# Attention B: six PSUM banks for cosines and numerators and one for half angles, in place of five and two, with PE's order to match

## The edit

The ring grows to six banks, so that no unit wraps, and both banks of a unit wait for the unit three back. The half angles have one bank, so that a part waits for ACT's log of the part before. PE's order changes: three parts used to be issued ahead of the first pair and three more in each pair, now one ahead and three in each, with part 3p+1 ahead of the pair's third cosine unit and the products behind part 3p+2. ACT's, DVE's and POOL's order stays.

```diff
-RING = 5
+RING = 6
...
-                psX = [ps(f"ab_psX{i}", [P, BANK], ctx=ctx) for i in range(2)]
+                psX = ps("ab_psX", [P, BANK], ctx=ctx)
...
                             for a in range(2):
-                                back = 3 - a
+                                back = RING // 2
                                 out = psC[:, bank_of(this, a), :]
                                 if this >= back:
 
                                     pe.wait_ge(c_taken, this - back + 1)
...
-                            if head > 0 or k > 1:
-                                pe.wait_ge(part_logged, head * n_bank_parts + k - 1)
-                            nc.tensor.matmul(psX[k % 2][:], per_right[:], f[:, i, c:c + BANK], start=True, stop=False)
-                            nc.tensor.matmul(psX[k % 2][:], minus_one[:], neg8[:, i, c:c + BANK], start=False,
+                            if head > 0 or k > 0:
+                                pe.wait_ge(part_logged, head * n_bank_parts + k)
+                            nc.tensor.matmul(psX[:], per_right[:], f[:, i, c:c + BANK], start=True, stop=False)
+                            nc.tensor.matmul(psX[:], minus_one[:], neg8[:, i, c:c + BANK], start=False,
                                              stop=True).then_inc(part_ready, 1)
...
                             for p in range(PAIRS):
                                 numerators(h, p)
-                            for k in range(3):
-                                minus_half_angle(h, k)
+                            minus_half_angle(h, 0)
                             next_cosines(0, [0, 1])
                             for p in range(PAIRS):
+                                minus_half_angle(h, 3 * p + 1)
+                                next_cosines(p, [2])
+                                minus_half_angle(h, 3 * p + 2)
+                                products(h, p)
                                 minus_half_angle(h, 3 * p + 3)
-                                products(h, p)
-                                minus_half_angle(h, 3 * p + 4)
-                                next_cosines(p, [2])
-                                minus_half_angle(h, 3 * p + 5)
                                 next_cosines(p, [3])
                                 next_cosines(p + 1, [0, 1])
...
-                            nc.scalar.activation(f[:, i, c:c + BANK], psX[k % 2][:], ACT.Ln, bias=1.0,
+                            nc.scalar.activation(f[:, i, c:c + BANK], psX[:], ACT.Ln, bias=1.0,
```

## The computation

```python
q, k = _l2norm(to_heads(q)), _l2norm(to_heads(k))
v = to_heads(v)
cos = einsum('bhsd,bhtd->bhst', q, k)
g_dist = arccos(clip(cos, -1.0 + EPS, 1.0 - EPS))
attn_score = (1.0 + g_dist) ** -3.2
n_r, n_c = sum(attn_score, -1), sum(attn_score, -2)
k_tilde = attn_score / n_r[..., :, None] / n_c[..., None, :]
probs = k_tilde / maximum(sum(k_tilde, -1, keepdims=True), 1e-12)
out = einsum('bhst,bhtd->bhsd', probs, v)
```

## Baseline

| | |
|---|---|
| median of 3 runs | 2981.58 us (2978.09 to 2988.79) |
| profiled execution | 2979.41 us, span 2977.7 us |
| spans of the 8 cores | 2943.4 to 2977.7 us |
| PE busy | 2177.6 us, 73% |
| DVE busy | 2564.4 us, 86% |
| ACT busy | 2363.5 us, 79% |
| POOL busy | 932.5 us, 31% |
| L1469, clips: DVE, 614 instructions for 512 units | 597.7 us |
| L1485, numerators: DVE, 615 instructions for 512 units | 590.8 us |
| L1375, cosine matmuls of one form: PE, 1024 | 406.0 us, mean 435 ns |

### Its profile

The page is one execution under the profiler, slowest core; times in us unless marked ns, Lnnn a source line. Parts: engine busy times, 40 slices in busy tenths (PEclk is TensorE's granted clock), DMA queues, the critical chain, the costliest instruction groups (busy, mean ns, idle before and its releaser), DMA issues. The chain is left out here.

```text
span 2977.7 us, 29352 instructions; the slowest of 8 cores (2943.4 to 2977.7 us)
## 1 busy us (share of the span) xinstructions
PE 2177.6 (73%) x10269; PEld 765.8 (26%) x10276; DVE 2564.4 (86%) x3506; ACT 2363.5 (79%) x2048; POOL 932.5 (31%) x546
## 2 busy tenths in 40 slices
PE   5899998899727667676676766768667686676746
PEld 3222222444401222222222222222222222122213
DVE  3889887455659999999999999999999999999943
ACT  1467776300339899999999999999999999999991
POOL 1122223100100427254271543615336253362500
PEclk8689999778957788888788887888878888788887
DMA  2000000100120000000000000000000000000001
GB/s 87 16 15 17 18 15 10 45 1 0 46 60 9 2 11 1 11 7 5 11 1 11 1 11 11 1 11 0 11 11 1 11 1 11 11 1 1 1 1 41
DMA packets 28114, 39.67 MB, mean 13 GB/s; under 512 B 5824, under 2 KB 22976, under 8 KB 27968
## 3 DMA queue, kind: packets, MB, share of 16 engines
q1 hardware_dynamic: 27968, 37.79, 4.6%
HBM read 27.62 MB, written 9.96 MB: 13 GB/s over the span
## 5 line engine op out<-in xcount | busy, mean ns | idle before, releaser
L1553 POOL TENSOR_TENSOR ab_f<-ab_f 128x3072 f32<-128x3072 f32 (+2 forms) x150 | 794.8, 5307 | 1177.3 <-DVE ab_neg L1475 1177.3
L1469 DVE TENSOR_SCALAR ab_f<-ab_psC 128x1024 f32<-128x1024 f32 (+1 forms) x614 | 597.7, 1034 | 33.3 <-PE ab_psC L1375 17.3
L1485 DVE TENSOR_TENSOR ab_f<-ab_psC,ab_f 128x1024 f32<-128x1024 f32 (+1 forms) x615 | 590.8, 1035 | 5.0 <-PE ab_psC L1379 3.3
L1404 PE MATMUL ab_psX<-ab_f,ab_per_right 128*128 128x512 f32 x640 | 364.1, 652 | 290.7 <-ACT ab_f L1583 290.2
L1375 PE MATMUL ab_psC<-ab_qs,ab_ks 97*128 97x512 bf16 (+1 forms) x1024 | 406.0, 435 | 176.4 <-DVE ab_f L1469 106.9
L1375 PE MATMUL ab_psC<-X 97*128 97x512 bf16 (+1 forms) x1024 | 397.7, 425 | 134.0 <-DVE ab_f L1469 99.5
L1592 ACT ACTIVATE ab_f<-ab_f 128x2048 f32<-128x2048 f32 x256 | 491.8, 1921 | 1.0
L1569 ACT ACTIVATE ab_f<-ab_f 128x4096 f32<-128x4096 f32 x128 | 454.8, 3608 | 23.1 <-POOL ab_f L1553 22.3
L1601 ACT ACTIVATE ab_f<-ab_f 128x4096 f32<-128x4096 f32 x128 | 450.7, 3603 | 1.0 <-DVE ab_f L1485 0.9
L1379 PE MATMUL ab_psC<-ab_neg,ab_two 128*128 128x512 fp8e4 x1024 | 409.8, 400 | 0.0
L589 ACT ACTIVATE aa_pt<-aa_ps 128x512 f32<-128x512 f32 (+3 forms) x640 | 302.0, 541 | 120.6 <-PE aa_ps L616 117.7
(11 more groups left out here) (185 smaller groups left out, 2018.2 us busy)
## 6 DMA issues: line engine op xcount, KB each, us to landing
f_ew<-in_expert_w SPq DMA_DIRECT2D x4, 1024.0 KB
aa_q<-parts_a_q SPq DMA_DIRECT2D x32, 96.0 KB
aa_k<-parts_a_k SPq DMA_DIRECT2D x32, 96.0 KB
parts_b_q<-pb_part SPq DMA_DIRECT2D x24, 128.0 KB
parts_b_k<-pb_part SPq DMA_DIRECT2D x24, 128.0 KB
X<-in_x SPq DMA_DIRECT2D x4, 512.0 KB, 7.8
parts_a_q<-pa_part SPq DMA_DIRECT2D x24, 64.0 KB, 2.0
parts_a_k<-pa_part SPq DMA_DIRECT2D x24, 64.0 KB, 2.0
```

What stands on the lines that cost most here:

```text
L1404: nc.tensor.matmul(psX[k % 2][:], per_right[:], f[:, i, c:c + BANK], start=True, stop=False)
L1469: last = nc.vector.tensor_scalar(place_of(n)[:, a:b, :], cosine, CLIP, -CLIP, ALU.min, ALU.max)
L1485: last = nc.vector.tensor_tensor(place_of(n)[:, a:b, :], numerator, place_of(n)[:, a:b, :], ALU.mult)
L1553: nc.gpsimd.tensor_tensor(cols, cols, cols, ALU.mult).then_inc(squared, 1)
```

## Expected

The prediction took DVE to pace attention B before the change, and a loop through DVE, PE and ACT after it. Its terms summed as 2982 + 270 - 12 + 27 = 3267 us; it predicted 3268 us, range 3215 to 3335 us.

## On the chip

The kernel now needs 8.4% more time.

| | before | after |
|---|---|---|
| median of 10 runs each | 2986.65 us | 3237.28 us |
| span of the profiled execution, slowest core | 2977.7 us | 3253.5 us |
| DVE busy | 2564.4 us | 2528.9 us |
| ACT busy | 2363.5 us | 2379.9 us |
| mean granted clock of PE, dies 0 and 1 | 0.844, 0.842 | 0.816, 0.822 |

The ratio of the times is 1.0836, with a 95% interval of 1.0806 to 1.0865: the kernel became some 250 us slower.

What follows compares the result with a forecast made beforehand.

Steps and rivals of the forecast that it cites:

- The loop: Attention B, each pair: scaling, three clips, cosine unit, part 3p+1, log, Exp, scaling close a loop of 10.8 us, not 7.5.
- scaling to the first clip: Attention B, first stretch of the pair's loop: from DVE's scaling to its first clip, 2.95 us.
- the log until the Exp: Attention B, ACT's stretch of the pair's loop: the log of part 3p+1, 0.60 us.
- Where the part had stood: PE's order in attention B before the change: part 3p+1 was issued more than a pair ahead.
- The first pair, without a sign pass: First pair of each head in attention B: pays about 1.6 us, against 3.3 us for each of five other pairs.
- PE's clock: Attention B: PE idles in gaps, so matmuls run slower; 0.3 us more in each of 90 loops, 27 us.
- DVE's 12 us come off: DVE in attention B: 205 extra split instructions at 0.06 us disappear with six banks, 12 us less.
- The sum: Whole kernel: 2982 + 270 - 12 + 27 = 3267 us; slower had chance 0.95.
- The other side: Attention B: parts still arrive ahead of ACT's logs, the loop stays open, 2970 us; chance of faster 0.03.

## Review

### Why the prediction was right, and which of its terms were off

**The cause.** The change is slower because it moved one half-angle part per pair behind PE's cosine units of the next head. PE issues in order; those units wait for banks that three of DVE's clips free; the clips wait for the products, these for the scaled values, these for ACT's Exp, and the Exp for the log of that very part. (A half-angle part is what PE forms in one PSUM bank for ACT to log; a clip is DVE's clipping of one cosine unit from the ring of banks into SBUF.) A stretch that DVE paced at 7.53 us a pair became a loop of 10.35 us in which every engine waits in turn. With two parts per pair moved ahead of the clips, and every bank as the change has it, the kernel took 2975.98 us instead of 3237.28 us (ratio to before 1.0076 instead of 1.0836). Moving the part so that two or four clips lay ahead of it, instead of three, made the shortest pair 9.21 or 11.47 us instead of 10.34. With both half-angle banks kept and only PE's order changed so that the loop closes, the kernel took 3498.22 us (ratio 1.1777), so the loss does not need the single bank.

**The loop: right, and nearly to size.** I had summed it to 10.8 us from single durations of the trace before; measured were 10.35. The terms, in us:

```
                                     forecast   measured
scaling to the first clip              2.95       2.58
three clips                            3.46       3.54
a cosine unit                          0.5        0.44
the part until its log starts          1.27       1.28
the log until the Exp                  0.60       0.49
Exp until the next scaling             2.06       2.02
```

The term mis-sized most is the first: it holds DVE's sign pass over the pair before, 2.66 us where I read it and 2.29 us in the loop, because at the slower pace POOL is done before the pass starts (last section). The log was taken with its whole 0.60 us, but the Exp starts 0.49 us after the log's start.

**Where the part had stood: misread, without effect on the sum.** The forecast said that part 3p+1 used to be issued more than a pair ahead. It was issued in the pair before, right behind its products, and stood there 1.92 us before its log and done some 0.6 us before it. In the kernel before, on core 6:

```profile
1384.73 1.13 PE L1404 MATMUL ab_psX<-ab_f,ab_per_right 128*128 128x512 f32 x2
...
1386.65 0.59 ACT L1583 ACTIVATE ab_f<-ab_psX 128x512 f32<-128x512 f32 x1
```

The slack was small. What counted was that no cosine unit that waits for a clip of the pair just scaled stood ahead of the part.

**The first pair, without a sign pass: the size right, the reason at best in part.** The forecast was a shorter round of the same loop, 1.6 us more; measured were 9.19 against 7.59 us. But with both parts moved ahead of the clips, where nothing of that loop is left, the first step was still 9.09 us. So nearly all of these 24 us in 15 heads come without the loop, too, and the agreement is largely luck. The traces point to the single half-angle bank, for which ACT waits 0.76 us before a head's second log and not at all with two banks; that was not tried by itself.

**PE's clock: right on average, and a guess.** I put 0.3 us on each loop because four matmuls had taken some 0.54 us each after a gap (the granted clock is 0.50 there, 1.2 GHz); the 0.3 itself was worked out from no row. The mean of the five full loops was 10.65 us on core 3, 0.3 above the shortest, and 10.58 to 10.89 us over the cores. It is not spread evenly, since some two thirds of the loops stay within 0.1 us of the shortest at their place in the head and the others lose more (11.80 us at a mean granted clock of 0.86).

**DVE's 12 us come off: only half of it.** The split instructions were indeed worth 13 us (590.4 + 585.1 us for all units against 597.7 + 590.8). But those in the clips were in steps where DVE now waits for ACT anyway. Only the rest of the head, from its eighth scaling to the next head's first, got shorter, by 0.4 us, 6 us in 15 heads.

**The sum.** Forecast were some 19 us a head, 285 us in all; measured were 17.1 us a head, 256 us, from the times between scalings on core 3 (17.4 us a head over all cores), and 250 us between the medians. The last head, which the forecast left out because no next one follows, took 8 us more as well, and is in no term.

**The other side.** Had the loop not closed, the forecast was about 2970 us, 12 us under the time before. With the parts moved ahead of the clips the kernel came to 2976 us, but the kernel before took 2947.4 us in the runs beside it, so it is still the slower one, by 0.3 to 1.2%. By the traces a head stays 1.5 us longer, 22 us in 15 heads, chiefly in its first step, and the last head 9 us, 31 us in all. So even in this order without the loop, six ring banks with one half-angle bank did not pay, though DVE's split instructions were gone. That the single bank is the reason is read from the traces and not tried by itself.

### What to carry to other kernels

When an order of issue changes on an in-order engine, follow each moved instruction through what now stands ahead of it, and on through every wait until you come back to it or to the start of the stretch: if you come back within one iteration, and the sum of that round is longer than the busiest engine's work in it, that sum is the new pace (10.35 us here, where no engine had more than 7.3 us of work). A ring of buffers makes such a path invisible in the code, since the wait hangs on a distance ("three units back") and not on a name; count which producer of the previous iteration it means. One part placed ahead of a wait instead of behind it took the kernel from 3237.28 to 3070.4 us, while the split instructions that the change was about cost DVE 13 us. And a change that acts in one stage is better measured inside it, from one repeated instruction to the next, when the stages ahead differ between cores by more than the effect sought.

### What the runs showed of the hardware

**DVE's sign pass depends on POOL.** The same instruction (128x4096 float32 to uint8, SBUF to SBUF) took 2.66 us in the kernel before and 2.29 us in the one after. Timeline before, POOL and DVE in the same pair:

```profile
1378.19 5.31 POOL L1553 TENSOR_TENSOR ab_f<-ab_f 128x3072 f32<-128x3072 f32 x1 [2.23 <-DVE ab_neg L1475]
...
1382.98 2.66 DVE L1475 TENSOR_SCALAR ab_neg<-ab_f 128x4096 uint8<-128x4096 f32 x1
```

POOL is busy until 1383.50, so the pass starts 0.52 us before POOL is done, and takes 0.37 us longer. After the change POOL had ended at 1602.44, well ahead of the pass at 1605.11. On core 3 in the two traces every pass without overlap took 2.29 or 2.30 us; with 0.23 us of overlap a pass took 2.38, with 0.51 us 2.66, with 0.68 us 2.83 and with 0.74 us 2.89. Over the kernel the change gave back 32 us of DVE's time (336.0 to 303.6 us for 128 passes), nearly all of it in pairs where DVE then waited. The Trainium skill, page "SBUF — State Buffer", section "Who interferes with whom", says that DVE in a mode with two ports and GpSimd take turns on a shared pair of ports, and that whoever comes second waits until the first is done. The traces agree: the pass grows by what the overlap grows, with some 0.14 us less than the overlap each time (0.37 us for 0.51), where POOL's spans are rough. No run here shows which mode the pass ran in.

**PE's clock fell in the loops, and a lower clock made the loop longer.** PE did the same 33 matmuls in the pairs compared. At a mean granted clock of 1.00 they kept it busy 6.55 us; at 0.64, with a wait for DVE of 2.37 us inside the pair, 10.35 us. Between 1000 and 2850 us, all of it attention B, the mean granted clock of the cores was 0.84 to 0.85 before, 0.84 with the parts ahead of the clips, 0.79 to 0.84 as changed, 0.78 to 0.82 with one clip less in the loop, 0.79 with one more and 0.71 in the slowest variant. So the longest loops had the lowest clock, but the clock does not follow the pace alone: with one clip less the loop was shorter and the clock no higher. The Trainium skill, page "TensorE: Matmul & The Clock Gate", section "What's actually happening", says that the throttled state is the default and that activity releases it. The traces agree in direction where the waits are longest, and one clip less stands apart from it.
